# A residual-row load moved ahead of its old place, and three of eight weight conversions moved to the start of the kernel

## The chip, the cores and the metric

One Trainium2 chip, all 8 cores, one program; each core computes one of the 8 batch rows (2048 tokens of 1024 numbers). The metric is the device time of the slowest core in microseconds (us). Every time in this document is a time of that kind or comes from one profiled execution, on whose slowest core (core 3) the rows were read.

## The reference

For each core, with `x` of shape 2048 x 1024 in float32:

```
xn  = layernorm(x)
out = x + local_attention(xn) + moe(xn)

local_attention: 16 heads of 64; windows of 256 queries; each sees its own 256 keys
                 and 128 on either side; softmax; output projection
moe:             8 experts, top 2 by a router; out = sum of weight * (h0 * silu(h1)) @ w2
                 with h0, h1 of width 2048
```

All weights come as float32. The kernel computes with bfloat16 weights.

## The kernel before, in words

**Stages.** Tokens are cut into 16 tiles of 128 rows. The start (0 to about 68 us) loads the tiles of `x`, normalizes the first eight (LN on ScalarE, into the tiles `xnr`), transposes them (XT) and computes their V. Then come the q/k projections of tiles 0 to 3 (QK, chunk 0, 16 groups of 8 matmuls, 68 to 96 us). Then come 64 attention units (8 windows times 8 pairs of heads, 98 to about 491 us): scores S, exponent, AV, a reciprocal and a product on VectorE. Between the units stands other work, placed by hand in the lists `fill[0]` to `fill[63]` (L50 to L88): q/k of later chunks, LN and XT of tiles 8 to 15, router logits (LG) and routing, and the output projection PROJ. The last stage (491 us to the end) runs 39 blocks of experts, whose weights are gathered by POOL.

**Order.** One list, `ORDER`, is made by `build_order` (L41). Every engine walks through it in order and does its own part of each entry, with semaphores between the engines. An engine that waits holds up everything that it has to do later. PE's psum banks for QK, V, PROJ and the like: once the start is over, two banks (`psg[0]` and `psg[1]`) are used in turn (L111), so that a group can start only when the group two before it has been evicted (`ghead`, L327).

**Queues.** SP issues plain loads and stores (queue q1 in the profile). POOL issues transfers that also convert float32 to bfloat16, and the gathers (queue q0). Both queues run on the same 16 DMA engines.

**Stores of the normalized rows.** After each LN, SP stores the tile `xnr` to DRAM (`xn_scratch`, L1120), for the expert stage. The first eight stores count up one semaphore, `d_xn8`. The tiles `xnr0` to `xnr3` lie where `qr[0]` is to be written, so VectorE waits for all eight stores ahead of the first q eviction (L853, in front of the eviction on L855):

```
if c == 0 and p == 0:
    v.wait_ge(d_xn8, 16 * 8)
```

**Weights on POOL.** In order: two loads of V weights (`wv`), four loads of q/k weights (`wqk2`, L1164, 1024 KB each), a small `b2p` (L1165), the projection weights `wp` after LG 7 (L1167), and then eight conversions (L1171): the float32 table `wa0` is copied expert by expert to a bfloat16 table `wa0b` in DRAM, 2048 KB written each. Each waits for a count of finished AV units (`s_av`): 8, 11, 19, 22, 25, 28, 31, 34. The converted table is first read late, when 53 AV units are done (L1215 to L1217).

**Residual rows on SP.** PROJ of tile ti adds the projected rows to the rows of `x`, which SP loads into an output buffer `ob[OBI[ti]]` ahead of it (`load_res`, L1105; VectorE waits for it on L955, in front of L958). The four buffers are used so: tiles 0, 2, 6, 10, 14 have buffer 0; tiles 1, 3, 7, 11, 15 buffer 1; tiles 4, 8, 12 buffer 2; tiles 5, 9, 13 buffer 3. A buffer can be loaded again only when its store has landed. At the end of PROJ of tile ti SP stores it (L1140) and then, for the tile before it, waits for that store to land and loads the next rows into that buffer (L1145 to L1148). So rows 2 are loaded when tile 1 is projected (unit 15), and rows 3 when tile 2 is projected (unit 20), behind a wait for all LN (L1142) and the loads of rows 4 and 5. PROJ of tile 3 stands in units 22 and 23, that of tile 4 in 25 and 27.

Of the kernel before, what the change touches and what calls it, by code (L numbers as in the profile page):

```python
# [17 lines left out]
NT = 16  # L18
NP = 8
NW = 8  # L20
NE = 8
# [6 lines left out]
OBI = [0, 1] + [0, 1, 2, 3] * 3 + [0, 1]  # L28
# [87 lines left out]
def build_program():  # L116
# [7 lines left out]
    wa0_in = nc.dram_tensor("wa0", [NE * 128, 8192], F32, kind="ExternalInput")  # L124
# [9 lines left out]
    wa0b = nc.dram_tensor("wa0_bf", [NE * 128, 8192], BF16)  # L134
# [133 lines left out]
    def sem(name):  # L268
        return stack.enter_context(nc.semaphore(name))
# [15 lines left out]
    d_cv = sem("d_cv")  # L285
# [9 lines left out]
    s_av = sem("s_av")  # L295
# [45 lines left out]
    def xplace(ti):  # L341
        return ti if ti < 8 else ti % 4
# [4 lines left out]
    def nplace(ti):  # L347
        return ti if ti < 8 else 8 + ti % 2

    def obcount(ti):  # L350
        return 16 * OBI[:ti + 1].count(OBI[ti])
# [746 lines left out]
    def sp_program(q):  # L1098
        def load_x(ti):
            q.dma_start(out=xs[xplace(ti)][:], in_=x_in[ti * 128:(ti + 1) * 128, :]).then_inc(d_x[xplace(ti)], 16)  # L1100

        def load_xT(j):
            q.dma_start(out=xTc[j % 2][:], in_=xTc_in[j * 128:(j + 1) * 128, :]).then_inc(d_xT[j % 2], 16)

        def load_res(ti):  # L1105
            q.dma_start(out=ob[OBI[ti]][:], in_=x_in[ti * 128:(ti + 1) * 128, :]).then_inc(d_xres[OBI[ti]], 16)

        load_x(0)
        q.dma_start(out=cf[:], in_=cf_in[:]).then_inc(d_cf, 16)
        for ti in range(1, 3):  # L1110
            load_x(ti)
        q.dma_start(out=bvb[:], in_=bv_in[None, :].partition_broadcast(128)).then_inc(d_bvb, 16)
        for ti in range(3, 8):
            load_x(ti)
        for it in ORDER:
            n = it[0]
            if n == "LN":
                ti = it[1]
                q.wait_ge(s_ln, ti + 1)
                q.dma_start(out=xn_hbm[ti * 128:(ti + 1) * 128, :],  # L1120
                            in_=xnr[nplace(ti)][:]).then_inc(d_xn8 if ti < 8 else d_xn[ti % 2], 16)
                if 8 <= ti < 12:
                    load_x(ti + 4)
            elif n == "V" and it[1:] == (6, 1):
                q.wait_ge(s_g, GUSE[it] + 1)
                load_xT(0)
                load_xT(1)
            elif n == "QK" and it[1] == 0 and it[3] == 0 and it[2] >= 4:
                q.wait_ge(s_g, GUSE[it] + 1)
                load_x(it[2] + 4)  # L1130
            elif n == "LG" and it[1] + 2 < 8:
                q.wait_ge(s_g, GUSE[it] + 1)
                load_xT(it[1] + 2)
            elif n == "RT1":
                load_res(0)
                load_res(1)
            elif n == "PROJ" and it[2] == 1:
                ti = it[1]
                q.wait_ge(s_gd, GCNT[GUSE[it]])
                q.dma_start(out=out_hbm[ti * 128:(ti + 1) * 128, :], in_=ob[OBI[ti]][:]).then_inc(d_o[OBI[ti]], 16)  # L1140
                if ti == 2:
                    q.wait_ge(s_ln, NT)  # L1142
                    load_res(4)
                    load_res(5)
                pt = ti - 1  # L1145
                for j in [j for j in range(ti, NT) if pt >= 0 and OBI[j] == OBI[pt]][:1]:
                    q.wait_ge(d_o[OBI[pt]], obcount(pt))
                    load_res(j)  # L1148
            elif n == "TAB":

                q.wait_ge(s_g, GUSE[("XT", 15)] + 1)
                q.wait_ge(d_xn[0], 16 * 4)
                q.wait_ge(d_xn[1], 16 * 4)
                q.dma_start(out=bt[:], in_=bt_in[:]).then_inc(d_bt, 16)


    def pool_program(g):
# [5 lines left out]
        for p in range(NP // 2):  # L1163
            g.dma_start(out=wqk2[p][:], in_=wqk_in[p * 128:(p + 1) * 128, :]).then_inc(d_qk[p], 16)  # L1164
        g.dma_start(out=b2p[:], in_=b2p_in[:]).then_inc(d_b2p, 16)  # L1165
        g.wait_ge(s_g, GUSE[("LG", 7)] + 1)
        g.dma_start(out=wp[:], in_=wp_in[:]).then_inc(d_wp, 16)  # L1167

        for e in range(NE):
            g.wait_ge(s_av, (8, 11, 19, 22, 25, 28, 31, 34)[e])  # L1170
            g.dma_start(out=wa0b[e * 128:(e + 1) * 128, :], in_=wa0_in[e * 128:(e + 1) * 128, :]).then_inc(d_cv, 16)  # L1171

        last_w = g.to_reg(NE * 128 - 1)
        last_t = g.to_reg(T - 1)
# [90 lines left out]
    with nc.Block() as block:  # L1265
        @block.tensor
        def _(t):
            pe_program(t)

        @block.vector  # L1270
        def _(v):
            dve_program(v)

        @block.scalar
        def _(s):
            act_program(s)

        @block.sync
        def _(q):
            sp_program(q)  # L1280

        @block.gpsimd
        def _(g):
            pool_program(g)
# [57 lines left out]
```

## Time and profile before

| what | value |
|---|---|
| median of 3 runs | 1402.44 us (1391.04 to 1407.09) |
| the profiled execution's own time | 1401.48 us |
| its span on the slowest core (core 3) | 1399.9 us |
| spans of the 8 cores | 1366.2 to 1399.9 us |
| PE busy on core 3 | 1272.1 us (91%) |
| VectorE (DVE), ScalarE (ACT), POOL busy | 50%, 32%, 30% |

The span runs from the first to the last instruction of the core; the time of the execution is 1.6 us longer. In the rows below, PE is the matmul engine, SPq and POOLq are the queues in which SP and POOL issue. A timeline row gives the start, the duration, the engine, the line, the operation with its tiles, how many were merged, and in brackets the idle time before it and what ended that. In the DMA view of a stretch, a queue's line gives the packets that started in the stretch, the megabytes that they wrote and their time as a share of the 16 DMA engines, and a transfer's line gives the issues in the stretch, the size and the time from issue to landing. A packet of 4 bytes is a transfer's semaphore update, one for each DMA engine.

### The profile page before, as it was taken

What the parts mean: (1) busy time and instruction counts of PE and PEld (TensorE: products, weight loads), DVE (VectorE), ACT (ScalarE), POOL (GpSimd) and SP (SyncE); (2) the same over time, 40 slices, a digit from 0 to 9 for tenths busy, and PEclk for the clock granted to TensorE, in tenths of its full rate; (3) what the DMA queues carried; (4) which work ended last, traced back from release to release, by engine and by line L of the source; (5) the groups of instructions that cost most, each with busy time, mean ns of one, the idle gap of its engine ahead of it and who ended that gap; (6) DMA issues with size and microseconds to landing.
All of it is one profiled execution on the core that took longest, in us unless ns stands there. A gap on an engine that the chain in (4) does not pass through costs nothing.

```text
span 1399.9 us, 27570 instructions; the slowest of 8 cores (1366.2 to 1399.9 us)
## 1 busy us (share of the span) xinstructions
PE 1272.1 (91%) x7530; PEld 615.4 (44%) x7530; DVE 700.2 (50%) x3298; ACT 454.5 (32%) x624; POOL 417.1 (30%) x410
## 2 busy tenths in 40 slices
PE   2899889488998899998998999999999999999996
PEld 1444444233454344443444444444444444444442
DVE  4416667387767754443443444444444444444441
ACT  2323435342445323232322232323332332323232
POOL 1000000000001024443444444444544444445432
PEclk9999999799999999999999999999999999999998
DMA  9925775788958757969849999769888859932122
GB/s 217 196 89 173 188 121 115 142 122 135 163 140 145 240 114 125 198 125 159 174 84 177 186 177 161 164 121 164 178 142 152 176 103 173 194 65 42 24 32 46
DMA packets 66281, 197.42 MB, mean 141 GB/s; under 512 B 39447, under 2 KB 39575, under 8 KB 55520
## 3 DMA queue, kind: packets, MB, share of 16 engines
q0 software_dynamic: 55344, 156.67, 64.2%
q1 hardware_dynamic: 10800, 38.98, 8.4%
q8 instruction: 79, 1.29, 0.4%
q14 instruction: 58, 0.48, 0.1%
HBM read 986.67 MB, written 49.81 MB: 740 GB/s over the span
## 4 chain that ended last, share of the span: by engine, by line
PE 72%; DMA 15%; DVE 5%; issue 3%; DVEq 2%; ACT 1%; SPq 0%; POOL 0%; ACTq 0%; POOLq 0%
PE ps L558 34%; PE psav L534 16%; DMA wex<-wa,idx_k 10%; PE psg L397 5%; PE psg L449 3%; PE psg L545 2%; PE psg L405 2%; PE psg L381 2%; PE ps L475 2%; DMA xs<-x 1%; DVE rc L965 1%; PE psav L498 1%; DMA ob<-x 1%; DMA xn_scratch<-xnr 1%; PE ps L381 1%
## 5 line engine op out<-in xcount | busy, mean ns | idle before, releaser
L558 PE MATMUL ps<-wex,xTb 128*128 x1872 | 431.1, 384 | 20.8 <-DMA wex<-wa,idx_k 17.9
L984 DVE STREAM_SHUFFLE ps<-cb 128x128 f32<-128x128 f32 x1248 | 285.5, 291 | 4.4 <-issue 1.4
L558 PEld LDWEIGHTS ps<-wex,xTb 128*128 128x128 bf16 x1872 | 180.7, 99 | 221.1 <-issue 32.8
L984 DVE LOAD_MASK_SELECT ps<-cb x1248 | 17.3, 14 | 443.7 <-ACT sil L1087 349.0
L534 PE MATMUL psav<-wex,acT 128*128 x936 | 221.0, 379 | 0.3 <-ACT yb L1071 0.3
L1060 ACT ACTIVATE acT<-psg 128x512 bf16<-128x512 bf16 x156 | 93.2, 597 | 344.8 <-PE psg L545 276.4
L1178 POOL DMA_INDIRECT wex<-wa,idx_k x114 | 114.1, 1001 | 252.5 <-PE ps L558 228.2
L1047 ACT ACTIVATE exp<-ps,c_shift 128x1024 bf16<-128x1024 f32 (+1 forms) x128 | 128.7, 1057 | 145.5 <-PE ps L475 145.2
L1087 ACT ACTIVATE sil<-ps 128x512 bf16<-128x512 f32 x156 | 93.1, 597 | 206.3 <-PE ps L558 188.8
L558 PE MATMUL ps<-sa,xTb 128*128 128x512 bf16 x624 | 141.0, 379 | 1.7 <-DVE ps L984 1.7
L397 PE MATMUL psg<-xnT,wqk 128*128 128x512 bf16 x512 | 121.2, 388 | 20.2 <-DVE ob L958 14.8
L1178 POOL DMA_INDIRECT wex<-wb,idx_k x114 | 113.0, 991 | 78.3 <-PE psav L534 57.1
L534 PEld LDWEIGHTS psav<-wex,acT 128*128 128x128 bf16 x936 | 90.0, 98 | 101.9 <-issue 0.7
L1006 DVE TENSOR_TENSOR act<-ps,sil 128x512 bf16<-128x512 f32 x156 | 107.6, 690 | 39.8 <-PE ps L558 28.4
L965 DVE RECIPROCAL rc<-psav 128x256 f32<-128x256 f32 x64 | 112.3, 1754 | 23.0 <-PE psav L503 20.1
L558 PEld LDWEIGHTS ps<-sa,xTb 128*128 128x128 bf16 x624 | 59.3, 98 | 66.4 <-issue 2.0
L397 PEld LDWEIGHTS psg<-xnT,wqk 128*128 128x128 bf16 x512 | 47.8, 99 | 81.8 <-issue 32.5
L534 PE MATMUL psav<-sb,acT 128*128 128x512 bf16 x312 | 73.7, 379 | 0.0
L1178 POOL DMA_INDIRECT sa<-wa_bf,idx_s x38 | 37.6, 990 | 106.4 <-PE ps L558 102.7
L1191 POOL DMA_INDIRECT out<-yb,tok_s x39 | 62.5, 1601 | 19.3 <-issue 10.0
L449 PE MATMUL psg<-wp,aot 128*128 128x512 bf16 x256 | 65.6, 402 | 0.0
L545 PEld LDWEIGHTS psg<-id_bf,act 128*128 128x128 bf16 x624 | 47.8, 98 | 38.8 <-issue 2.4
(202 smaller groups left out, 1027.3 us busy)
## 6 DMA issues: line engine op xcount, KB each, us to landing
wa_bf<-wa POOLq DMA_DIRECT2D x8, 2048.0 KB, 23.4
xs<-x SPq DMA_DIRECT2D x16, 512.0 KB, 6.0
xTc<-xTc SPq DMA_DIRECT2D x8, 1024.0 KB, 6.3
ob<-x SPq DMA_DIRECT2D x16, 512.0 KB, 16.7
out<-ob SPq DMA_DIRECT2D x16, 512.0 KB, 10.7
wex<-wa POOLq DMA_DIRECT2D x3, 2048.0 KB
xn_scratch<-xnr SPq DMA_DIRECT2D x16, 256.0 KB, 12.8
wqk<-wqk POOLq DMA_DIRECT2D x4, 1024.0 KB, 27.3
```

Of the source, the lines that this page charges most:

```text
L397: m = t.matmul(ps[:], wqk[p][:, o:o + 128], xnT[c % 2][:, k * 512:(k + 1) * 512], start=k == 0, stop=k == 7)
L449: m = t.matmul(ps[:], aot[w % 2][:, o:o + 128], wp[:, p * D + h * 512:p * D + (h + 1) * 512], start=False, stop=p == NP - 1)
L534: m = t.matmul(psav[h][:], acT[s % 3][:, j * 128:(j + 1) * 128], rhs, start=nn == 0 and j == 0, stop=nn == 3 and j == 3)
L545: m = t.transpose(psg[0][:].bitcast(BF16)[:, j * 128:(j + 1) * 128], act[s % 2][:, j * 128:(j + 1) * 128], id_bf[:])
L558: m = t.matmul(dst, xTb[b % 2][:, k * 128:(k + 1) * 128], rhs, start=False, stop=k == 7, skip_group_check=True)
L965: v.reciprocal(rc[u % 2][:], psav[u % 2][:, 256:512])
L984: m = v.stream_shuffle(bank[:, q * 128:(q + 1) * 128], cb[b % 2][:], [lane] * 32)
L1006: v.tensor_tensor(act[s % 2][:], ph0[s % 2], sil[s % 2][:], ALU.mult).then_inc(s_act, 1)
L1047: s.activation(out=e3, in_=p3, func=AF.Exp, bias=c_shift[:], scale=1.0 / 8.0).then_inc(s_exp, 1)
L1060: s.activation(out=acT[q % 3][:], in_=psg[0][:].bitcast(BF16)[:, 0:512], func=AF.Copy).then_inc(s_at, 1)
L1087: s.activation(out=sil[q % 2][:], in_=ph1[q % 2], func=AF.Silu).then_inc(s_sil, 1)
L1178: g.indirect_dma_start(out=out, out_offset=None, in_=table[:], in_offset=bass.IndirectOffsetOnAxis(ap=idx[:, b:b + 1], axis=0), bounds_che ...
```

## The change

SP: behind the store of tile 0 it waits at once for that store and loads rows 2; behind the store of tile 1 it waits for that store and loads rows 3. At tile 2 no such load is left. From tile 3 on all is as before. POOL: the conversions of experts 0 to 2 stand directly behind the loads of `wqk` and `b2p`, without a wait; those of experts 3 to 7 follow `wp`, at 9, 19, 23, 27 and 31 finished AV units.

```diff
-                pt = ti - 1
-                for j in [j for j in range(ti, NT) if pt >= 0 and OBI[j] == OBI[pt]][:1]:
+                pt = ti if ti < 2 else ti - 1
+                for j in [j for j in range(pt + 1, NT) if ti != 2 and OBI[j] == OBI[pt]][:1]:
                     q.wait_ge(d_o[OBI[pt]], obcount(pt))
                     load_res(j)
...
         g.dma_start(out=b2p[:], in_=b2p_in[:]).then_inc(d_b2p, 16)
+
+        def convert(table, w, e, sm):
+            g.dma_start(out=table[e * 128:(e + 1) * 128, :], in_=w[e * 128:(e + 1) * 128, :]).then_inc(sm, 16)
+
+        for e in range(3):
+            convert(wa0b, wa0_in, e, d_cv)
         g.wait_ge(s_g, GUSE[("LG", 7)] + 1)
         g.dma_start(out=wp[:], in_=wp_in[:]).then_inc(d_wp, 16)
 
-        for e in range(NE):
-            g.wait_ge(s_av, (8, 11, 19, 22, 25, 28, 31, 34)[e])
-            g.dma_start(out=wa0b[e * 128:(e + 1) * 128, :], in_=wa0_in[e * 128:(e + 1) * 128, :]).then_inc(d_cv, 16)
+        for e in range(3, NE):
+            g.wait_ge(s_av, (9, 19, 23, 27, 31)[e - 3])
+            convert(wa0b, wa0_in, e, d_cv)
```

## Rows read from the trace of the kernel before

**Rows 1.** The page, slices of the span (40 of 35 us): DMA engines
```profile
DMA  9925775788958757969849999769888859932122
```

**Rows 2.** Waits of 95 to 492 us: engine, line, releaser: us, times, longest
```profile
DVE ob L958 <- DMA ob<-x: 18.7, 1, 18.7
...
ACT xnr L1021 <- DMA xn_scratch<-xnr: 6.5, 1, 6.5
```

**Rows 3.** Timeline of PE, 255 to 283 us, around the longest gap
```profile
259.13 1.90 PE L397 MATMUL psg<-xnT,wqk 128*128 128x512 bf16 x8
275.39 3.57 PE L397 MATMUL psg<-xnT,wqk 128*128 128x512 bf16 x8 [14.36 <-DVE ob L958]
```

**Rows 4.** Timeline of SP, 60 to 500 us: stores and loads around units 15 to 22
```profile
209.31 6.21 SPq L1140 DMA_DIRECT2D out<-ob  x2
...
228.14 20.82 SPq L1120 DMA_DIRECT2D xn_scratch<-xnr  x3
...
252.69 2.92 SPq L1106 DMA_DIRECT2D ob<-x  x3
```

**Rows 5.** Timeline of POOL, 0 to 500 us: weight loads and conversions
```profile
30.73 0.57 POOL L1165 DMA_DIRECT2D b2p<-b2p  x1
155.19 0.56 POOL L1167 DMA_DIRECT2D wp<-wp  x1 [123.89 <-PE psg L413]
160.67 0.52 POOL L1171 DMA_DIRECT2D wa_bf<-wa  x1 [4.92 <-PE psav L503]
...
251.09 0.50 POOL L1171 DMA_DIRECT2D wa_bf<-wa  x1 [22.96 <-PE psav L503]
```

**Rows 6.** DMA views of 251:252, 255:255.6 and 209:209.5 us: transfers issued there
```profile
wa_bf<-wa POOLq DMA_DIRECT2D x1, 2048.0 KB, 20.0
...
ob<-x SPq DMA_DIRECT2D x1, 512.0 KB, 19.4
...
out<-ob SPq DMA_DIRECT2D x1, 512.0 KB, 3.4
```

**Rows 7.** Timeline of DVE, 66 to 73 us: the first q eviction
```profile
69.98 0.75 DVE L855 TENSOR_SCALAR qr<-psg,cf 128x512 bf16<-128x512 f32 x1 [1.58 <-PE psg L397]
```

**Rows 8.** DMA views of 56:57 (store of tile 7) and 64:80 us (queues)
```profile
xn_scratch<-xnr SPq DMA_DIRECT2D x1, 256.0 KB, 12.5
...
q1 hardware_dynamic: 574, 2.61, 42.8%
q0 software_dynamic: 72, 0.22, 8.2%
```

**Rows 9.** DMA view of 228:247 us: two stores beside one conversion
```profile
q1 hardware_dynamic: 288, 0.52, 9.7%
...
xn_scratch<-xnr SPq DMA_DIRECT2D x2, 256.0 KB, 17.4
```

**Rows 10.** DMA view of 234:243 us, inside that conversion
```profile
q0 software_dynamic: 48, 1.57, 101.7%
q1 hardware_dynamic: 48, 0.10, 3.2%
```

**Rows 11.** DMA views of 286:287, 301:302, 322:324 us: conversions issued at 286.80, 301.37, 322.99
```profile
wa_bf<-wa POOLq DMA_DIRECT2D x1, 2048.0 KB, 23.1
...
wa_bf<-wa POOLq DMA_DIRECT2D x1, 2048.0 KB, 28.6
...
wa_bf<-wa POOLq DMA_DIRECT2D x1, 2048.0 KB, 25.2
```

**Rows 12.** DMA views of core 4 (220:229 us) and core 6 (184:193 us): one conversion each
```profile
wa_bf<-wa POOLq DMA_DIRECT2D x1, 2048.0 KB, 14.9
...
wa_bf<-wa POOLq DMA_DIRECT2D x1, 2048.0 KB, 23.4
```

**Rows 13.** Windows view: stretch, PE, PEld, DVE, ACT, POOL busy, PEclk, DMA share, GB/s
```profile
75.00:80.00 5.00, 5.00 (x25) 2.24 (x23) 0.75 (x1) 1.37 (x2) 0.00 (x0) 1.00 0.00 0
...
275.00:282.00 7.00, 6.61 (x21) 2.13 (x23) 6.13 (x19) 0.69 (x1) 0.00 (x0) 0.60 0.00 0
```

## The prediction

> **What bounds the kernel now.** I read the page first, then the waits of the attention stage, then timelines of PE, SP and POOL, and the DMA view of short stretches. PE is busy for 91% of the span, so what can be won here are gaps of PE in the attention stage, and what can be lost are new ones. The slices of the page show that the DMA engines are not evenly loaded [rows 1]: slices 0 and 1 (0 to 70 us) are full, slice 2 (70 to 105 us) stands at 2 tenths, and from slice 4 on they are mostly at 7 or more. The reader should see an empty place in slice 2, and right ahead of it a full one.
>
> The waits name two DMAs that reach the compute engines after the start [rows 2]. The larger is VectorE's wait of 18.7 us for the rows of tile 3. It leaves PE idle for 14.36 us, from 261.0 to 275.4 us, because the q/k group that PE has next needs a psum bank that VectorE has yet to empty [rows 3]. SP issues those rows as the third of three loads at about 255 us [rows 4]; they land 19.4 us later, at 274.4 us, while a conversion issued at 251.09 us takes 20.0 us, to 271.1 us [rows 5, 6]. A 512 KB transfer without such company lands in 3.4 us [rows 6]. So small SP transfers wait for the conversions, which is what both halves of the change are about.
>
> How much they wait can be counted. From 234 to 243 us, inside one conversion, queue q0 started 48 packets and q1 48 [rows 10]. By the megabytes, a q0 packet is 32 KB and a q1 packet 2 KB: the engines take turns, one packet each, however unequal the sizes. A conversion is 2048 KB / 32 KB = 64 packets, 4 on each of 16 engines. The two stores of normalized rows beside it have 128 rows each, 16 packets per engine, and both landed only with the conversion, after 17.4 us in the middle [rows 9].
>
> **The change part by part: SP.** The store of tile 0 is issued at 209.31 us and lands in 3.4 us [rows 4, 6]; SP now stands still until 212.7 us and loads rows 2. The store of tile 1, some 6 us later, lands at about 219 us, and rows 3 are loaded then. Queued behind these waits on SP is the store of normalized rows at 228.14 us [rows 4], 9 us later: nobody waits for SP. No conversion is in flight then (the one behind 11 units is gone). If one were, that store would be late by up to the 18.7 us that rows 3 were, and ScalarE would wait for it. Rows 3 are in place at about 224 us for a use at about 257 us. The load at tile 2 goes. PE's gap of 14.36 us goes with it: PE's next group can start at 261.0 us, since nothing else that it needs is late there. **Gain 14.4 us**; no more than VectorE's 18.7, and if something else takes its place, nothing.
>
> What is late next: rows 4 and 5, issued at 252.7 us [rows 4]. They were held by the conversion at 251.09 us (22 units); in the new order the next one comes at 23 units, at about 259 us, when two 512 KB loads of some 3.4 us each have just landed. Were one caught, it would come 19 us after that, at 278 us, for a use (tile 4, before at 285 us) now at 270 us: 8 us back, and I take zero. ScalarE's wait of 6.5 us for a store [rows 2] stays, since the conversion at 19 units stays.
>
> **POOL, the late conversions.** Those at 9, 19, 23, 27 and 31 units stand in for 8, 11, 19, 22, 25, 28, 31 and 34. The first is queued behind `wp` in either version, as `wp` is issued only 5.5 us before [rows 5]. Each costs POOL 0.5 us of issue, and the table is first read 53 units in. I take zero, both ways: apart from the waits in rows 2 no compute engine of core 3 waited for a DMA in that stage.
>
> **POOL, the three early conversions.** They are issued at about 31 us, behind `b2p` [rows 5], in the same queue as the q/k weights, so they start when those have drained. That is at about 66 us: from 64 us on q0 moved only 0.22 MB [rows 8]. The DMA engines are empty from 75 us [rows 13], so at a first look the place is free. It isn't, because of what q1 still holds at 64 us. From there to 80 us it moved 2.61 MB; the two loads of `xTc` (1024 KB each) are 2.10 MB of that; the other 0.51 MB are about 250 rows of 2 KB, the stores of normalized rows of tiles 6 and 7. q0 has 27 to 72 packets left (0.22 MB at 8 KB each, or all that are counted), taking turns with as many of these; I take 40. About 210 remain when q0 reaches the conversions: 13 per engine (11 to 14 by the two ends), against 3 x 4 = 12 conversion packets per engine. So these stores land when the third conversion does, or nearly.
>
> VectorE waits for exactly these stores: the first q eviction waits for all eight. Today it starts at 69.98 us and waits for PE [rows 7]; the last store was issued in 56 to 57 us and landed 12.5 us later, at about 69 us [rows 8]. There is no slack. With VectorE held, PE can do two QK groups and then stands: both banks are full. ScalarE, SP and POOL then wait for PE.
>
> How long do three conversions take in a row? Three later ones, issued at 286.80, 301.37 and 322.99 us, each before the one ahead had landed, landed at 309.9, 330.0 and 348.2 us [rows 11]: spacings of 20.1 and 18.2 us, 19.15 in the mean. So the stores land at 66 + 3 x 19.15 = 123.4 us. The first eviction moves from 70.0 to 123.4 us, and PE goes on 0.75 us later, at 124.2 instead of 71.4 us. **Loss 52.7 us.** Bounds: by the quickest single conversion of the cores that I looked at, 14.9 us [rows 12], 66 + 44.7 = 110.7 us, a loss of 40; by the slowest undisturbed one, 23.4 us [rows 12], 136.2 us, a loss of 65.5. I take the spacing, as it is a run of conversions on full queues with the other cores at the same work.
>
> The loads of `xTc` follow at about 130 us for a use at 150; `x` rows of tiles 8 on are issued later still, on empty engines. After a long gap PE's clock is lower: in the 7 us after the old gap it was granted 0.60 of full [rows 13], at most 7 x 0.4 = 2.8 us. The old gap's cost goes and the new one's comes: zero, 2.8 either way.
>
> The Trainium skill (page "HBM Reference", section "Specifications (TRN2)") gives about 358 GB/s for each core when both cores of a pair stream. A conversion reads 4.19 MB and writes 2.10, so by that three take 53 us instead of 57; an estimate, and the sum by it would be 4 us less. The spacing above is of this kernel, and it stands.
>
> **Sum.** Against the profiled execution's own 1401.5 us (the median of the runs is 1402.4, one us above): 1401.5 + 52.7 - 14.4 = 1439.8, say **1440 us**. Its own range: 1401.5 + 40 - 18.7 = 1423 and 1401.5 + 65.5 + 2.8 - 13.4 = 1456 (one us less won than the gap).
>
> **Rivals.** (a) The conversions hide, and the kernel is *faster*: the stores of tiles 6 and 7 leave q1 before the conversions' first packets, so VectorE isn't held. For it: slice 2 is nearly empty, and those stores are only 0.5 MB. Against it: the turns of one packet each in rows 10. It is decided by how late the eviction comes: up to 85 us the change still gains; with no delay it gives 1401.5 - 14.4 = 1387. (b) q1 gets two or three small rows in a turn, so that the 13 rows take 5 to 7 turns of 19.15 / 4 = 4.8 us: the eviction at 66 + 24 to 34 = 90 to 100 us, a loss of 19 to 29, 1406 to 1416. For it: 2 KB rows are small. Against it: again rows 10. (c) Some nine rows in a turn: two turns, 66 + 9.6 = 75.6 us, a loss of 5, 1392. Nothing in the rows speaks for it. (d) With all eight cores converting in step at the start, each conversion takes as long as the slowest of rows 11, 28.6 us: 66 + 85.8 = 152 us, a loss of 81, 1468. Against it: that figure includes time queued behind another conversion.
>
> On (c): the Trainium skill (page "DMA: Bandwidth & Descriptors", section "Queues, rings and completion order") says that a DMA engine goes round its queues by whole packets, typically of 9 to 17 descriptors. If each row were a descriptor and a turn took nine, the stores would be through in two turns. In rows 10 the trace counts 48 rows against 48 conversion packets, so I give it little.
>
> **How the numbers follow.** Forecast 0.72; (a) 0.07; (b) 0.10; (c) 0.05; (d) 0.06. Within 1% is 1387 to 1416, about what a measurement of this kernel can tell from no change. (a) is on its lower edge and counts as faster; (b) and (c) as no change, less 0.02 of (b) beyond the edge; the forecast and (d) as slower: 0.07, 0.13, 0.80. The range for 8 in 10 takes the forecast's own, 1423 to 1456, and reaches down to most of (b): 1406 to 1458. It leaves out (a), (c), (d).
>
> **What would show it.** Right: VectorE's first q eviction at 111 to 136 us with a wait for a DMA ahead of it, PE idle from 71 us to there, the last stores of the first eight landing 50 us or more after issue, and no gap at PROJ of tile 3, with rows 3 loaded about 30 us ahead. Wrong: the eviction at 70 us while the conversions run, or a q1 that moves several packets for each of q0; or a wait for rows 4 or 5 at 25 units, which would take back part of the 14.4.

## The result, and the profile after

The changed kernel takes 1442.03 us in the median of four runs, against 1403.34 us for the kernel before; the ratio is 1.031 (95% interval 1.0245 to 1.0381). It is slower, by about 39 us in the medians. Some executions of any kernel here fall into a slower state, with a lower granted clock on some cores: the ratios, and the times given with the experiments, are of the fast executions alone, which are 1439.29 and 1438.91 us for the changed kernel. The profiled execution took 1439.29 us, with a span of 1437.6 us on core 3, the slowest again.

The slices of the page, to be held against [rows 1]; the rows are PE, the clock that PE was granted (in tenths), and the DMA engines:

```profile
PE   2805998888899889999999898999998999999996
...
PEclk9957999999999999999999999999999999999998
DMA  9996357278445964898896998869979759943122
```

Slice 2 (72 to 108 us) is now full on the DMA engines, as the change wanted, and PE does nothing in it. The waits of 60 to 560 us (engine, line, what it waited for: us in total, times, longest), against [rows 2]:

```profile
DVE qr L855 <- DMA xn_scratch<-xnr: 54.9, 1, 54.9
PE psg L397 <- DVE qr L855: 52.7, 1, 52.7
...
ACT xnr L1021 <- DMA xn_scratch<-xnr: 7.9, 1, 7.9
```

VectorE's wait for residual rows is gone, and a wait for the stores of the normalized rows has come, three times as long. The timelines of VectorE and of PE at that place, against [rows 7]:

```profile
122.19 0.75 DVE L855 TENSOR_SCALAR qr<-psg,cf 128x512 bf16<-128x512 f32 x1 [54.87 <-DMA xn_scratch<-xnr]
```

```profile
66.90 3.61 PE L397 MATMUL psg<-xnT,wqk 128*128 128x512 bf16 x16
123.19 27.08 PE L397 MATMUL psg<-xnT,wqk 128*128 128x512 bf16 x112 [52.68 <-DVE qr L855]
```

PE does two QK groups of 8, has both banks full, and stands until VectorE empties the first. The DMA views of 55:57 us (store of tile 7, issue to landing) and of 80:100 us (queues), against [rows 8, 10]:

```profile
xn_scratch<-xnr SPq DMA_DIRECT2D x1, 256.0 KB, 66.6
...
q0 software_dynamic: 80, 2.10, 95.9%
q1 hardware_dynamic: 79, 0.14, 2.1%
```

A 256 KB store that took 12.5 us takes 66.6. While the conversions run, each of their packets lets one packet of q1 pass, 80 to 79. And PROJ of tile 3, where the old gap was [rows 3], in VectorE's timeline of 300 to 320 us:

```profile
313.93 0.69 DVE L958 TENSOR_TENSOR ob<-ob,psg 128x512 f32<-128x512 f32 x1 [1.82 <-PE psg L449]
```

It waits 1.8 us for PE and not for a DMA. SP's timeline shows both sides of the balance. First the changed kernel, then one more row of the kernel before:

```profile
283.65 20.57 SPq L1120 DMA_DIRECT2D xn_scratch<-xnr  x3
...
325.63 0.34 SPq L1140 DMA_DIRECT2D out<-ob  x1
```

```profile
285.65 0.34 SPq L1140 DMA_DIRECT2D out<-ob  x1
```

The stores of unit 18 are 55.5 us later than before (283.65 against 228.14 in [rows 4]). The store of tile 3, behind the old gap, is 40.0 us later (325.63 against 285.65). So 15.5 us came back between the two, and the span ends 37.7 us later.

### The profile page after: what moved, and what is told of

It is laid out like the page before. It is cut to its first block, busy times and chain, and to the rows that moved or that the text cites. A ratio compares the mean times of both kernels' runs of the same rounds, so it can differ in the third digit from the quotient of the medians.

```text
span 1437.6 us, 27567 instructions; the slowest of 8 cores (1405.5 to 1437.6 us)
## 1 busy us (share of the span) xinstructions
PE 1275.7 (89%) x7530; PEld 617.2 (43%) x7530; DVE 701.2 (49%) x3298; ACT 456.5 (32%) x624; POOL 417.0 (29%) x410
## 4 chain that ended last, share of the span: by engine, by line
PE 74%; DMA 11%; DVE 5%; another core or an unknown queue 4%; issue 3%; DVEq 2%; ACT 1%; SPq 0%; POOL 0%; ACTq 0%; POOLq 0%
PE ps L558 34%; PE psav L534 16%; DMA wex<-wa,idx_k 7%; PE psg L397 5%; PE psg L449 4%; PE psg L545 2%; PE psg L405 2%; PE psg L381 2%; PE ps L475 2%; PE psav L498 1%; DVE rc L965 1%; DMA xn_scratch<-xnr 1%; DMA xs<-x 1%; PE ps L381 1%
## 5 line engine op out<-in xcount | busy, mean ns | idle before, releaser
L558 PE MATMUL ps<-wex,xTb 128*128 x1872 | 430.6, 384 | 17.6 <-DMA wex<-wa,idx_k 16.9
L558 PEld LDWEIGHTS ps<-wex,xTb 128*128 128x128 bf16 x1872 | 180.5, 99 | 217.5 <-issue 28.6
L397 PE MATMUL psg<-xnT,wqk 128*128 128x512 bf16 x512 | 122.7, 392 | 58.5 <-DVE qr L855 52.7
L558 PE MATMUL ps<-sa,xTb 128*128 128x512 bf16 x624 | 141.0, 379 | 1.4 <-DVE ps L984 1.4
L558 PEld LDWEIGHTS ps<-sa,xTb 128*128 128x128 bf16 x624 | 59.4, 98 | 66.0 <-issue 1.6
L855 DVE TENSOR_SCALAR qr<-psg,cf 128x512 bf16<-128x512 f32 x32 | 23.9, 748 | 83.2 <-DMA xn_scratch<-xnr 54.9
```

Source lines behind the costliest of these rows:

```text
L397: m = t.matmul(ps[:], wqk[p][:, o:o + 128], xnT[c % 2][:, k * 512:(k + 1) * 512], start=k == 0, stop=k == 7)
L558: m = t.matmul(dst, xTb[b % 2][:, k * 128:(k + 1) * 128], rhs, start=False, stop=k == 7, skip_group_check=True)
```

## The experiments

All ratios are to the kernel before, run on the same chip, with 95% intervals.

**The SP half alone** (`e1_sp_only`): the kernel before with the new load of rows 2 and 3 and its eight conversions as they were.

```diff
-                pt = ti - 1
-                for j in [j for j in range(ti, NT) if pt >= 0 and OBI[j] == OBI[pt]][:1]:
+                pt = ti if ti < 2 else ti - 1
+                for j in [j for j in range(pt + 1, NT) if ti != 2 and OBI[j] == OBI[pt]][:1]:
```

> Only the SP half: rows 2 and 3 loaded behind their own stores, all eight conversions where they were. Theory (taking turns; the loss is all POOL's early conversions, the gain is the gap at PROJ of tile 3): no wait of VectorE at the first q eviction (about 70 us), no gap of PE of 14 us at PROJ of tile 3, time 14 us below before: about 1389 us, 1383 to 1395. Rows 4 and 5 are still caught by the conversion at 22 units, so a wait of up to 8 us at PROJ of tile 4 may take back part of it. Rival (SP's new waits cost something, or the gap only moves to another tile): about 1403 us, with a wait of about the same size at another PROJ.

Measured: 0.9992 (0.9955 to 1.0028), no change: the rival. The profile says why. On core 0 no engine waits for residual rows, and that core's span is 1371.1 us. On core 7, the slowest, the waits of 250 to 420 us have:

```profile
DVE ob L958 <- DMA ob<-x: 30.5, 1, 30.5
PE psg L433 <- DVE ob L958: 24.5, 1, 24.5
```

The wait is at PROJ of tile 6. Core 6 has one of 19.4 us and core 5 one of 9.3, there too. On cores 1 and 2 one of some 20 us came as early as tile 4, where up to 8 us had been expected; cores 0, 3 and 4 have none. Core 7's POOL shows how close the conversions now stand:

```profile
255.21 0.50 POOL L1171 DMA_DIRECT2D wa_bf<-wa  x1 [26.11 <-PE psav L503]
273.84 0.50 POOL L1171 DMA_DIRECT2D wa_bf<-wa  x1 [18.13 <-PE psav L503]
289.25 0.50 POOL L1171 DMA_DIRECT2D wa_bf<-wa  x1 [14.91 <-PE psav L503]
310.85 0.50 POOL L1171 DMA_DIRECT2D wa_bf<-wa  x1 [21.10 <-PE psav L503]
337.19 0.50 POOL L1171 DMA_DIRECT2D wa_bf<-wa  x1 [25.84 <-PE psav L503]
```

Conversions are released by finished units. Once the gap is gone, those at 22, 25 and 28 units follow each other after 15 to 19 us, and a conversion takes about 20. Before, the gap lay between the first two of them, and they were 35.7 us apart (251.09 and 286.80 us, [rows 5, 11]). So q0 is hardly ever empty, and the rows of SP pass one per turn until another PROJ runs into them. The DMA view of core 7 from 285 to 330 us, and the load of rows 6 there, issued at about 274 us:

```profile
q0 software_dynamic: 178, 4.78, 96.4%
q1 hardware_dynamic: 181, 0.41, 3.5%
...
ob<-x SPq DMA_DIRECT2D x1, 512.0 KB, 88.5
```

The spacing alone doesn't decide it, though. On core 0, without a wait, the same three conversions are issued at 251.41, 269.70 and 285.11 us, just as close. There, beside as many packets of q0 from 285 to 330 us, twice as many of q1 started, and rows 6 landed after 43.0 us, in time:

```profile
q0 software_dynamic: 177, 4.75, 85.0%
q1 hardware_dynamic: 346, 1.26, 9.5%
...
ob<-x SPq DMA_DIRECT2D x1, 512.0 KB, 43.0
```

The first of these conversions took 20.0 us on core 0 and 25.1 on core 7, and no run here shows why. So the close spacing makes rows late on both cores; that a few us per conversion then decide whether a PROJ stands for them is argued from these two cores, not shown. On five of eight cores all or part of the old gap moved to a later tile, and the slowest core sets the time.

**The POOL half alone** (`e2_pool_only`): the changed kernel with `pt = ti - 1` and the old list of rows to load.

> Only the POOL half: three early conversions, five later; rows 3 loaded at tile 2 as before. Theory: the first q eviction waits until about 122 us, as in the changed kernel, and PE loses 52.7 us. The load of rows 3 comes about 4 us ahead of the conversion at 23 units instead of behind that at 22, as the third of three loads; if the conversion was all that held it, the gap at PROJ of tile 3 shrinks to 0 to 5 us although SP is as before: 1442 to 1448 us. Rival (SP's order carries the gain, not the move of the conversion): the gap of 14 us stays, 1456 us.

Measured: 1.0304 (1.0223 to 1.0385), 1440.6 us. On core 3, its slowest, the waits of 60 to 480 us:

```profile
DVE qr L855 <- DMA xn_scratch<-xnr: 47.9, 1, 47.9
PE psg L397 <- DVE qr L855: 45.7, 1, 45.7
DVE ob L958 <- DMA ob<-x: 4.7, 1, 4.7
...
PE psg L397 <- DVE ob L958: 0.8, 2, 0.5
```

With SP as it was, the wait of 18.7 us falls to 4.7, and PE's share of it to under 1 us (2.2 us at most on the other cores). SP's timeline, to be held against [rows 4] and the store of tile 3 in the result's section, has the stores of unit 18 and the store of tile 3:

```profile
277.22 18.26 SPq L1120 DMA_DIRECT2D xn_scratch<-xnr  x3
...
317.94 0.34 SPq L1140 DMA_DIRECT2D out<-ob  x1
```

They are 49.1 and 32.3 us later than before, so 16.8 us came back between the two without SP's half. The load of rows 3 now has no conversion ahead of it, as the one at 22 units has moved to 23: that does nearly all of it. The time is that of the changed kernel, so SP's half adds nothing that can be measured once the conversions have moved.

**Four early conversions** (`e3_four_early`).

```diff
-        for e in range(3):
+        for e in range(4):
             convert(wa0b, wa0_in, e, d_cv)
...
-        for e in range(3, NE):
-            g.wait_ge(s_av, (9, 19, 23, 27, 31)[e - 3])
+        for e in range(4, NE):
+            g.wait_ge(s_av, (19, 23, 27, 31)[e - 4])
```

> Four conversions behind the q/k weights instead of three, the one at 9 units gone. Theory (the queues take turns, so the stores wait for as many conversion packets as they have rows and semaphore updates left, some 13 to 17 for each engine, not for all that is queued): the first q eviction at 122 to 132 us, 0 to 10 us later than with three; time 1442 to 1452 us. Rival (the stores wait until the queue of conversions is empty): one more conversion of 19 us, eviction at about 141 us, time about 1461 us.

Measured: 1.0259 (1.0161 to 1.0357), 1436.6 us in two runs. VectorE on core 3:

```profile
121.68 0.75 DVE L855 TENSOR_SCALAR qr<-psg,cf 128x512 bf16<-128x512 f32 x1 [52.14 <-DMA xn_scratch<-xnr]
```

A fourth conversion in the queue costs the stores next to nothing, 121.7 against 122.2 us on this core. On the eight cores the eviction comes at 116 to 128 us, against 117 to 125 in `e2_pool_only`, which has three; the rival wanted 141. So they don't wait for the queue of conversions to empty; they wait for as many turns as they have packets. The time lies below the 1442 to 1452 us that were expected: the four conversions cost no more than three.

**The wait split in two** (`e4_split_wait`): the first q eviction waits for the stores of tiles 0 to 3 alone.

```diff
                 if c == 0 and p == 0:
-                    v.wait_ge(d_xn8, 16 * 8)
+                    v.wait_ge(d_xn4, 16 * 4)
+                if c == 1 and p == 0:
+                    v.wait_ge(d_xn8, 16 * 4)
...
-                            in_=xnr[nplace(ti)][:]).then_inc(d_xn8 if ti < 8 else d_xn[ti % 2], 16)
+                            in_=xnr[nplace(ti)][:]).then_inc(d_xn4 if ti < 4 else d_xn8 if ti < 8 else d_xn[ti % 2], 16)
...
```

> The changed kernel, but the first q eviction waits only for the stores of tiles 0 to 3, whose tiles lie where it writes; those of tiles 4 to 7 have a semaphore of their own, awaited at the first q eviction of chunk 1 (their place is overwritten there). Theory (the loss comes through this one wait): VectorE evicts at about 70 us again. The next that the conversions hold is the load of xTc 0, behind the same stores in q1, needed at 98.7 us: it lands at about 126 us, so a gap of 27 to 33 us at the first LG takes the place of the 52.7; time about 1420 us, 1412 to 1426. Rival (PE would have stood still for the conversions anyhow, for memory bandwidth or another wait): no change, about 1442 us.

Measured: 1.0118 (1.0078 to 1.0157), 1416 us. VectorE evicts at 71 us, and PE stands later. Its timeline on core 3:

```profile
131.15 6.01 PE L406 MATMUL psg<-xTc,cf 128*8 128x256 f32 x16 [30.87 <-DMA xTc<-xTc]
```

So the wait on L853 was where the loss entered, and behind it stood the next transfer of the same queue.

**One early conversion, behind a gate and without it, three behind the gate, and none** (`f1_one_gated`, `f2_one_ungated`, `f3_three_gated`, `f4_none_early`). The gate lets the loads of `xTc`, and the stores ahead of them, land first. `f1_one_gated`, against the changed kernel:

```diff
+        g.wait_ge(d_xT[1], 16)
-        for e in range(3):
-            convert(wa0b, wa0_in, e, d_cv)
+        convert(wa0b, wa0_in, 0, d_cv)
...
-        for e in range(3, NE):
-            g.wait_ge(s_av, (9, 19, 23, 27, 31)[e - 3])
+        for e in range(1, NE):
+            g.wait_ge(s_av, (9, 11, 17, 23, 27, 31, 35)[e - 1])
```

`f2_one_ungated` is this without the gate; `f3_three_gated` is the changed kernel with the gate alone; `f4_none_early` has no early conversion and eight at 8, 11, 17, 23, 27, 31, 35 and 43 units.

> The changed kernel with one early conversion instead of three, issued only when the first two loads of xTc have landed (about 73 us), the other seven at 9, 11, 17, 23, 27, 31 and 35 units. Theory (stores and loads of SP lose only where conversions stand ahead of rows that are soon needed, and rows 3 to 7 keep their time as long as conversions in units 22 to 34 are some 4 units apart): no wait of VectorE at the first q eviction; the conversion runs from 73 to about 93 us and holds nothing that is needed before 98 us; ScalarE's wait of some 7 us for a store of normalized rows is gone too, since no conversion is issued from 18 to 22 units; no gap at PROJ of tile 3 to 6. About 17 us below before: 1383 us, 1376 to 1392. Rival (the SP half alone showed that gaps come back later on some cores; they do here too): no change, 1395 to 1405.

Measured: 0.9879 (0.9833 to 0.9925), 1381.8 us: faster than either kernel, by some 1.2% against the kernel before, with an interval that stays below 1. VectorE's first q eviction and POOL's conversion on core 3:

```profile
72.02 0.75 DVE L855 TENSOR_SCALAR qr<-psg,cf 128x512 bf16<-128x512 f32 x1 [1.58 <-PE psg L397]
```

```profile
76.25 0.53 POOL L1168 DMA_DIRECT2D wa_bf<-wa  x1 [45.21 <-DMA xTc<-xTc]
```

No engine but POOL waits for a DMA for more than 1.5 us on that core between 60 and 450 us.

> The same, but the one early conversion stands directly behind the q/k weights. Theory of turns: 4 conversion packets for each engine go ahead of 4 of some 13 to 15 rows, the rest follows at once: the first q eviction at 66 + 19 = 85 to 91 us, PE loses 14 to 20 us against the gated one; 1400 us, 1393 to 1408. Rival (the wait grows with the whole backlog of small rows, not with the conversions' packets): an eviction at about 122 us, as with three, and 1435 us.

Measured: 0.9997 (0.9961 to 1.0032), 1397.7 us. On core 3:

```profile
89.48 0.75 DVE L855 TENSOR_SCALAR qr<-psg,cf 128x512 bf16<-128x512 f32 x1 [20.88 <-DMA xn_scratch<-xnr]
```

One conversion delays the eviction to 89.5 us where three delay it to 122: a price of some 17 us for the first and 16 for each of the next two. The whole gain of `f1_one_gated` goes into it (0.9997 / 0.9879 = 1.012, 17 us).

> The changed kernel, its three early conversions issued only when the first two loads of xTc have landed (about 73 us). Theory: the first q eviction is at 70 us, but the conversions now run until about 131 us and take turns with the loads of x rows 8 to 11 (issued at 84 to 94 us); rows 8 are needed at about 104 us and land at 120 to 130, so VectorE waits there and PE loses 15 to 28 us instead of 52.7: 1402 to 1420 us. Rival (once the stores are through, the empty slice hides three conversions): about 1388 us, with no wait for rows 8.

Measured: 1.0142 (1.0087 to 1.0198), 1416.5 us in two runs. The waits of 60 to 480 us on core 2, its slowest:

```profile
DVE st L815 <- DMA xs<-x: 26.7, 2, 20.9
PE psg L405 <- DMA xTc<-xTc: 12.0, 1, 12.0
```

With the stores through, the conversions take turns with the rows of `x` and with the later `xTc`. The place in slice 2 holds one conversion and not three; two weren't tried.

> The SP half, no early conversion: eight at 8, 11, 17, 23, 27, 31, 35 and 43 units (the last behind the first load of the expert stage's weights). Theory: what the SP half lacked was not the early place but conversions far enough apart; so the gap at PROJ of tile 3 goes and none comes back at tiles 4 to 7, and the time is that of the gated early conversion, some 17 us below before: 1383 us, 1376 to 1392. Rival (three conversions have to leave the attention stage before the SP half is worth anything): 1395 to 1405 us, with waits of VectorE for rows at a later PROJ.

Measured: 0.9921 (0.9885 to 0.9956), 1384.4 us. Its rows are at times a little late; core 7 has the most, in the waits of 60 to 480 us:

```profile
DVE ob L958 <- DMA ob<-x: 14.2, 3, 7.8
```

So all eight conversions can stay in the attention stage, if they are far enough apart: here the closest two are 20.4 us apart, where they were 14.6 on core 3 of the kernel before and 15.4 on core 7 of `e1_sp_only`. The early place isn't needed for most of the gain; the intervals of this run and of `f1_one_gated` overlap.

## Why the prediction came out, and where a step of it missed

**The loss: mechanism and size as forecast.** The stores landed at 122.2 us where 123.4 was worked out, on all cores the eviction fell between 116 and 122 us (bounds 111 and 136), and PE stood for 52.68 us where 52.7 was put down. That the last two agree to the decimal is luck: the landing was 1.2 us early, and QK also began 1.1 us earlier. The step that carried it, turns of one packet each, holds in the profile after (80 to 79). `e3_four_early` and `f2_one_ungated` show its two consequences: no more turns than the stores have packets, and one conversion at a third of the price.

**Rival (a)**, that the conversions hide, fell with the profile; `f3_three_gated` shows that even with the stores out of the way slice 2 isn't free for three. **Rivals (b) and (c)**, several rows to a turn, are excluded by the same count, and by the eviction at 122 us. The Trainium skill's rule that a DMA engine goes round its queues by whole packets (page "DMA: Bandwidth & Descriptors", section "Queues, rings and completion order") agrees with that count, 80 packets of q0 to 79 of q1. A turn here was one row of 2 KB, though, not nine. **Rival (d)**, 28.6 us for each conversion, fell: the stores were through at 122 us, not at 152.

**The gain: right in sum, wrong in its cause.** 14.4 us were forecast for the removed gap and 15.5 came back between unit 18 and PROJ of tile 3. But the prediction gave them to SP's earlier load, and took zero for the late conversions, "both ways". That is the step that failed. It had half of the reason in hand: it counted on the move from 22 to 23 units for rows 4 and 5, and didn't ask what the same move does for rows 3. SP's load alone brought nothing on the slowest core (0.9992), because the gap moved to tile 4 or 6; the conversions' new places alone brought 16.8 us. That the sum came out all the same is luck, as the change holds both halves.

Two things in the new places can have done it: no conversion stands ahead of the load of rows 3, and five conversions, 20.4 us or more apart, stand where eight had been as close as 14.6. `e2_pool_only` shows both together. `e1_sp_only` shows what close conversions do to later tiles, and `f4_none_early` keeps eight, spreads them, and takes less time than before. No run moves the one conversion and leaves the others.

**The clock.** The zero for it nearly held. In the first 2.8 us behind the new gap PE was granted 0.50 of full clock, 1.2 GHz, and from 130 us on 1.00, 2.4 GHz. The 112 matmuls behind the gap took 27.08 us, where 128 at 1.00 took 27.8 before: 2.8 us too long (27.08 - 27.8 x 112 / 128). The old gap gave back 1.7 us on its first group alone (3.57 against 1.90 us, [rows 3]); that is part of the 15.5.

Left open: the stage of the experts (from its first matmul on L558 to the end of the span) took 884 to 910 us on the cores of the profiles here, longest on core 3 in eight of the ten, though the change touches nothing in it. So a gain of the attention stage doesn't show one for one in a single profile's span; the verdicts above rest on the ratios. The start of that stage shows the attention stage by itself: 482 to 500 us on the eight cores before, 517 to 536 in the changed kernel, 471 to 508 in `e1_sp_only`, 465 to 476 in `f1_one_gated`, and 463 to 483 in `f4_none_early`.

## What to carry to other kernels

An empty slice of the DMA engines says nothing about the queue in front of it: before a bulk transfer is moved there, count the packets that small transfers still have to send, and who waits for them, for here they passed at one per bulk packet. Issue it behind a wait for the last small transfer that is needed soon, and check what is issued next, too. And where bulk transfers are released by progress of the work, removing a stall brings them closer together: look at their spacing against their duration before counting the stall as won.

## What the runs showed of the hardware

The price of bulk in the other queue grows with what is queued only up to the packets that the small queue still holds. One conversion delayed the eviction by 17 us, three by 52, and a fourth by next to nothing more. In the stretch of 66 to 122 us the changed kernel's q0 started 215 packets and q1 224, semaphore updates of 4 bytes included in both:

```profile
q0 software_dynamic: 215, 5.80, 93.8%
q1 hardware_dynamic: 224, 0.50, 3.3%
```

So q1 had half of the turns and moved less than a tenth of the bytes.
